# One attention and low-rank feed-forward layer on one core: the product with ones behind the projection's half in the fifth step, instead of in front of it

## What was changed

In the fifth step the projection's half is issued ahead of the product with ones, and so the product with ones stands directly ahead of the context's products. `odd_slot` waits until VectorE has read the maxima of the step before. Nothing else is moved.

```diff
                     if n < last_step:
                         scores(n + 1)
+                    if kt in at_out and pb > QUAD:
+                        odd_slot(n)
+                        project(pb, at_out.index(kt))
+
                     if kt == at_sum and pb > 0:
                         odd_slot(n)
                         sum_keys(pb - 1)
-                    if kt in at_out and pb > QUAD:
-                        odd_slot(n)
-                        project(pb, at_out.index(kt))
                     context(n)
```

## The computation

```python
# x: (4, 1024, 256); 16 query heads of 16, 4 key heads of 16, 4 value heads of 64
x = x + attn(layernorm(x))
x = x + ffn(layernorm(x))

def attn(x):
    qkv = x @ W_attn
    q, k, v = ...                      # heads split off, rope on q and k
    scores = einsum('bkgqd,bkld->bkgql', qg, k) / D_K ** 0.5
    ctx = einsum('bkgql,bkle->bkgqe', softmax(scores), v)
    return ctx @ W_out + b_out

def ffn(x):
    gates = softmax(x @ W_router + b_router); top 2 of 6 experts
    return x @ W_base + b_base + (x @ A_s) @ B_s + routed low-rank experts
```

## Baseline

| | |
|---|---|
| median of 3 runs | 1264.49 us (1262.45 to 1266.71) |
| profiled execution, its own time | 1263.92 us |
| span of the profile | 1262.0 us |
| PE busy | 1190.6 us (94%) |
| ACT busy | 981.7 us (78%) |
| DVE busy | 880.4 us (70%) |
| POOL busy | 841.9 us (67%) |
| PE busy in 410 to 1100 us | 689.97 of 690.00 us, clock 1.00 |
| ACT busy in 410 to 1100 us | 623.77 of 690.00 us |

### Its profile

The page is one execution under the profiler, slowest core; times in us unless marked ns, Lnnn a source line. Parts: engine busy times, 40 slices in busy tenths (PEclk is TensorE's granted clock), DMA queues, the critical chain, the costliest instruction groups (busy, mean ns, idle before and its releaser), DMA issues. The chain is left out here.

```text
span 1262.0 us, 20466 instructions
## 1 busy us (share of the span) xinstructions
PE 1190.6 (94%) x5824; PEld 487.7 (39%) x5824; DVE 880.4 (70%) x1346; ACT 981.7 (78%) x2067; POOL 841.9 (67%) x873
## 2 busy tenths in 40 slices
PE   6885598999999999999999999999999999999887
PEld 4653122333333333333333333333333333333554
DVE  5877566677777777777777777777777777773686
ACT  3444488899999999999999999998999899986121
POOL 6886299677777777777777777777777677767110
PEclk9998599999999999999999999999999999999999
DMA  4657211111111121111211111111211111100011
GB/s 146 191 184 209 76 27 48 49 48 48 48 49 48 48 49 48 48 49 48 49 49 48 49 49 48 49 48 49 48 48 49 48 48 48 36 3 2 26 50 59
DMA packets 64725, 74.51 MB, mean 59 GB/s; under 512 B 25729, under 2 KB 39794, under 8 KB 64626
## 3 DMA queue, kind: packets, MB, share of 16 engines
q1 hardware_dynamic: 64066, 72.54, 21.0%
q10 hardware_dynamic: 560, 0.79, 0.2%
HBM read 53.36 MB, written 19.92 MB: 58 GB/s over the span
## 5 line engine op out<-in xcount | busy, mean ns | idle before, releaser
L1018 DVE TENSOR_REDUCE negm<-ps 128x1 f32<-128x1024 f32 x512 | 625.8, 1223 | 272.7 <-PE ps L814 272.7
L983 ACT ACTIVATE probs<-ps 128x512 f32<-128x512 f32 x1024 | 557.3, 599 | 102.9 <-PE ps L829 90.9
L738 POOL TENSOR_TENSOR key_sums<-key_sums,probs 128x512 f32<-128x512 f32 x384 | 491.2, 1279 | 217.8 <-ACT probs L983 208.0
L843 PE MATMUL ps<-probs,vg 128*64 128x512 f32 x2048 | 555.8, 621 | 1.0 <-ACT probs L983 0.8
L933 ACT ACTIVATE ps<-ps,negm 128x1024 f32<-128x1024 f32 x256 | 278.6, 1088 | 18.1 <-DVE negm L1018 18.1
L814 PE MATMUL ps<-k,q 48*128 48x512 f32 x1024 | 259.1, 506 | 23.6 <-ACT ps L933 19.0
L814 PEld LDWEIGHTS ps<-k,q 48*128 48x128 f32 x1024 | 97.2, 188 | 434.4 <-issue 297.8
L829 PE MATMUL ps<-q,k 50*128 50x512 f32 x1024 | 208.6, 403 | 5.9 <-DMA q<-shift_rows 3.1
L843 PEld LDWEIGHTS ps<-probs,vg 128*64 128x64 f32 x2048 | 102.0, 135 | 160.4 <-ACT probs L983 94.5
L735 POOL TENSOR_TENSOR key_sums<-probs 128x512 f32<-128x512 f32 x64 | 81.6, 1274 | 54.5 <-ACT probs L983 54.5
L829 PEld LDWEIGHTS ps<-q,k 50*128 50x128 f32 x1024 | 97.8, 187 | 26.0 <-ACT probs L983 16.8
(11 more groups left out here) (82 smaller groups left out, 996.4 us busy)
## 6 DMA issues: line engine op xcount, KB each, us to landing
q<-qk_parts SPq DMA_DIRECT2D x384, 64.0 KB, 2.7
qk_parts<-parts_t SPq DMA_DIRECT2D x16, 512.0 KB, 4.0
k<-qk_parts SPq DMA_DIRECT2D x64, 128.0 KB
vg<-v_rows SPq DMA_DIRECT2D x32, 256.0 KB, 8.2
xs<-in_L_attn_x_dram SPq DMA_DIRECT2D x8, 512.0 KB, 5.1
v_rows<-v_out SPq DMA_DIRECT2D x8, 512.0 KB, 5.0
k<-qk_parts SPq DMA_DIRECT2D x64, 64.0 KB
q<-shift_rows SPq DMA_DIRECT2D x256, 2.0 KB
```

What stands on the lines that cost most here:

```text
L738: nc.gpsimd.tensor_tensor(total, total, new, ALU.add).then_inc(b_sum, 1)
L843: mm = nc.tensor.matmul(ps[h * DV:(h + 1) * DV, bank_ctx, :], vg[pb // 2 % KRING][:, kt, :], probs[:, n % RING, h, :], start=(kt == 0), st ...
L983: nc.scalar.activation(probs[:, n % RING, h, :], ps[:, bank_scores(n, h), :], ACT.Exp).then_inc(b_exp2, 1)
L1018: nc.vector.tensor_reduce(negm[:, pb % 4, j % TPB:j % TPB + 1], ps[:, bank:bank + 2, :], AX.XY, ALU.max, negate=True).then_inc(b_max, 1)
```

## Timing with the edit

The edit saved 0.65% of the run time.

The kernel after the change takes 1256.16 us (median of 4 runs, 1255.45 to 1258.71); the kernel before, run beside it, takes 1265.15 us (4 runs). The ratio is 0.9935, 95% interval 0.9912 to 0.9957. The forecast was 1256.5 us.

The account below looks back on a forecast made before the run. The prediction took TensorE to bound the stretch where the change acts; 59 blocks at 0.15 us give at most 8.9 us, of which it took 8 us, for 1256.5 us, 1253 to 1264 in 8 of 10 cases.

Parts of the forecast that it names:

- The fixed part of 0.15 us: Fifth step on TensorE, sum next to context: one group start's fixed cost goes, 0.15 us in each of 59 blocks.
- Its rival: Sum and context: the 0.15 us belongs to each instruction, nothing is gained, 1264 us; chance of the same 0.23.
- form: Number type and array shape of a TensorE product together; a new one seems to need an empty array.
- ScalarE's logarithm: Fifth step: starts up to 0.4 us later, ends about 605.8, still ahead of the maximum scores needing its bank at 606.34.
- The rival that ScalarE hands those 0.4 us on in each block: TensorE waits for ScalarE in each block, 59 x (0.40 - 0.15) = 15 us, 1279 us; chance of slower 0.07.
- 8 us of at most 59 x 0.15 = 8.9 us: Total gain in blocks 5 to 63: 8.9 us at most, 8 us taken; chance of faster 0.70.

## Looking back

### Why the prediction was right

**The main cause.** The kernel went from 1265.15 to 1256.16 us because one change of the array's shape is gone from each of 59 blocks. TensorE bounds these blocks, and at the changes of shape that were put in or taken out here it lost a fixed time: the next products' weights were not loaded while the products before them still ran, and the next products started later. With the product with ones next to the context's products, which use the same shape (128 rows, 64 columns), one such change is gone: the product with ones took 0.483 us in the mean instead of 0.581 us and the context behind it 0.957 us instead of 1.009 us, 0.150 us less for both. In the trace after the change the context's weights load from 601.85, 0.22 us ahead of their product at 602.07; without a neighbour of the same shape the load and the first product start together. About 0.10 us of the gain lies between the last products with ones and the next group's first (0.316 us before, 0.216 us after), and 0.05 us in the context's first two products (0.480 and 0.429 us). How much of the 0.10 us is the late load and how much something else in the change of shape, no run separates.

**The fixed part of 0.15 us.** The prediction took it from two groups of one shape and number type, the product with ones (0.58 us for 256 columns) and the context's (1.01 us for 512), as what is left when the columns' share is subtracted, and gave it to the start of a group. Its rival gave it to each instruction; then nothing would have been gained. The measured 0.098 + 0.052 us, with as many instructions as before, decides for the start. A kernel that went the other way, with the product with ones between two parts of the projection's half, has one such start more than before and took 1277.83 us against 1263.59 us of before; 0.21 us in each of 59 blocks had been forecast for it, and a block took 0.216 us more.

The Trainium skill, TensorEngine Tiling (Array Packing), section Key Properties, states that changing the tiling mode, and not just the tile, drains the engine. This case agrees: a start between two shapes cost 0.15 to 0.22 us, and at the place that the change made, where two groups of one shape touch, no such time was lost.

**That it is the shape and not the waits.** Between the product with ones and the projection stood three waits on semaphores. With those waits put ahead of both, in the order of before, the kernel took 1264.90 us against 1263.59 us (ratio 1.0009, 0.9995 to 1.0023), and the projection's weights still loaded only 0.58 us behind the start of the sum. The waits were not what held the weights back.

**What "form" meant was loose.** The prediction named number type and shape together (fp32r or fp32, 128x128 or 128x64) and did not ask which of them counts. For its sum that made no difference, as the product with ones and the context agree in both. With ones 128 columns wide, which took 1284.31 us because the wide product itself took 0.956 us, the product's weights loaded during the fp32r products of the projection, and the context's no longer during the sum of the same number type: in these two places the shape counts, the number type does not. With the wide ones the context went back to 1.01 us, though the order was that of the change.

**ScalarE's logarithm.** The prediction let it start up to 0.4 us later and expected TensorE not to notice. It starts 0.44 us later in its step (1.93 us behind the step's scores instead of 1.49 us) and its result is there at 602.66, ahead of the scores at 603.02 that need the bank. The rival that ScalarE hands those 0.4 us on in each block, for 1279 us, did not come true. A small part does come back: the scores just ahead of the first step's projection take 0.364 us instead of 0.329 us. In that place the weights of the scores load at 608.30, when ScalarE, which began its two exponentials at 607.63 and takes 0.603 us for one in the mean, has just finished the one that these scores wait for; this link is read from the times and was not tried by itself.

**The size.** The prediction took 8 us of at most 59 x 0.15 = 8.9 us, and gave no sum for the 0.9 us between. A block went from 15.799 to 15.672 us, 0.127 us less, or 7.5 us in 59 blocks, and the span of the profile fell by 7.8 us. What was given back, mainly 0.035 us at the first step's scores, the prediction had not named, so that 8 us came so near is partly luck. The medians differ by 9.0 us; the interval of the ratio, 0.43% to 0.88%, is 5.4 to 11.1 us of 1265.15 us, and holds 7.8 us as well.

### What to carry to other kernels

Where TensorE is the bound, look at which products stand next to each other and in what shape of the array: a group of small products can cost less next to one of the same rows and columns, here 0.48 us instead of 0.58 us for the same sum. The sign in a trace is a first weight load that starts together with its own product; two groups of one shape and different length, without a neighbour of that shape, tell the fixed price by subtraction. Before moving a product for this, check when its result is needed: here the sum came 0.4 us later for ScalarE, and 0.36 us were left until a bank was wanted.

### What was not expected of the hardware

The two heads' products with ones, made 128 columns wide, took twice the time that they took 64 columns wide. In the narrow shape four instructions over 256 columns took 0.483 us, in the wide shape 0.956 us, the same number of instructions over the same columns of data. The two heads' narrow products write to different halves of the array's columns, and the trace shows two instructions at a time. These are the first products in narrow windows, after the change and with the wide ones, and the second of the wide ones:

```profile
601.58 0.44 PE L858 MATMUL ps<-key_sums,ones 128*64 128x256 f32 x2
```

```profile
610.43 0.38 PE L860 MATMUL ps<-key_sums,ones 128*128 128x256 f32 x1
610.65 0.38 PE L860 MATMUL ps<-key_sums,ones 128*128 128x256 f32 x1
```

The narrow ones start in twos, less than 0.01 us apart, at 601.58 and at 601.85; the wide ones start one by one, 0.22 us apart.

Weights were loaded ahead between fp32r and fp32 products of one shape (0.11 us ahead of the sum's first product, during the projection's), and were not between fp32 products of two shapes. The Trainium skill, TensorE: Matmul & The Clock Gate, section The mechanism in Part 3, states in its list that weight loads overlap running products only when the row group differs; ahead of the list it also names a background weight buffer as a place to which a load is pulled ahead. This case differs from the list: the sum and the context both use all 128 rows, and the context's weights loaded from 601.85 while the sum's products, begun at 601.58, ran until the context's at 602.07. The measurement decides, and it does not show where the early load went.
